# A 3x3 positional convolution: from point sums inside the normalization loop to band matrices in a stage of its own

## The chip, the cores and the metric

The kernel runs on one NeuronCore of one Trainium2 chip. The metric is device time of the whole program in microseconds (us), lower is better. An instruction trace of one execution stands beside the times.

## The reference, cut to what matters

An image `x` of 2 x 64 channels x 256 x 256 in float32 goes through two blocks (d = 0, 1) and then through a second layer that this change doesn't touch. A block begins with a depthwise 3x3 convolution that is added to the image, and goes on with a layer norm over the 64 channels, whose result feeds attention over windows:

```python
x = x + _conv(x, pos_w[i], pos_b[i], 1, groups=x.shape[1])   # 3x3, one filter per channel
y = x.transpose(0, 2, 3, 1)
y = y + _attn(_ln(y, ln1_g[i], ln1_b[i]), qkv_w[i], qkv_b[i], lepe_w[i], lepe_b[i], wo_w[i], wo_b[i])
y = y + _glu(_ln(y, ln2_g[i], ln2_b[i]), ...)
x = y.transpose(0, 3, 1, 2)
```

Inside `_attn` the values (`vimg`, a 64x64 product of the normalized image) also go through a depthwise 5x5 convolution ("lepe").

## The kernel before

A program runs in stages, one after the other, and each ends with a barrier and a clearing of semaphores. For each block d the stages are `weights` (folds the parameters), `positional`, `routing`, `attention`, `lepe`, `mixing` and `glu`; after both blocks comes `layer1`. DRAM tensors carry the image between stages: `IMG` (input), `X1` (image after the positional convolution), `XH` (normalized image), `V` (values), `POOL` (sums over 4x8 pixels).

In `positional`, `mixing` and `glu` the 128 partitions hold 64 channels of two neighbouring image rows ("row pairs"). An image n (of 2) has 128 row pairs; a strip is 8 of them (`SRP`), and there are 16 strips (`STRIPS`). A strip of one image is called a strip-image here; there are 32 per stage. It has 4 units of 2 row pairs, 512 columns each (`UNIT`, `COLS`), or 2 quads.

The positional convolution of `positional` works on quads with a minimal-filtering form along the width: GpSimd (`input_sums`, L532 to L535) makes four sums of neighbouring columns, TensorE makes four "points" of 512 columns from them with two matrices each (`point`, L632, matrices `posm` that `weights` builds at L323 to L338), and ScalarE and VectorE put even and odd columns together again (L697, L757, L758, L774, L750). In the same loop TensorE centres the image over channels (L655), forms variances from squares (L665), spreads the reciprocal deviations back over the channels by four transposes per unit (L676) and makes the values (L648). VectorE makes reciprocals (L762, L765), products (L780) and, once per strip-image, the sums for `POOL` (L735). SyncE issues all DMAs.

Each engine runs its own instruction list, in which work of several quads or units is interleaved by "lags": at(k) in a loop body is the quad or unit k steps back. `run_strips` sets SyncE's order: `load(s + 1, n)`, then `store(s, n)`, for n = 0, 1. So it issues the load of strip-image j + 3 only when all stores of strip-image j have been issued.

`lepe` (L1355 and around) already holds rows on the partitions: a partition is a row, 64 rows of a half image block for two parities of the row pair, and a depthwise filter is a band matrix per channel and column shift. It takes 32 steps of 4 channels, 5 matmuls of 512 columns per channel, with three input buffers; SyncE loads, ScalarE's queue stores. `mixing` (L1473 to L1551) runs the same normalization on units that `first_norm` of the change runs: centre, variance, spread, and one 128x128 product per unit.

Of the kernel before, what the change touches and what calls it, by code (L numbers as in the profile page):

```python
# [181 lines left out]
def layer0(nc, I, sem, sbt, pst, clear, c, IMG, X1, XH, V, AO, Y, X2, XH2, POOL, VS, RR):  # L182
# [4 lines left out]
    posm = sbt(ctx, "posm", [P, 2, 4, P])  # L187
    posb = sbt(ctx, "posb", [P, 1])
# [21 lines left out]
        r_loaded00 r_loaded01 r_loaded10 r_loaded11 row_stored0 row_stored1 row_stored2  # L210
        row_conv row_scaled row_ready middle_loaded middle_stored
# [19 lines left out]
def weights(nc, I, d, sbt, pst, clear, c, w_loaded, link, allsems,  # L231
            posm, posb, glum, gvm, wn, wt, wq, wkv, wv, wod, attb, fc2, fc2b, dwb):
# [5 lines left out]
    with ExitStack() as ph:  # L238
# [7 lines left out]
        posw = sbt(ph, "posw", [P, 3, 3])  # L246
        posp = sbt(ph, "posp", [P, 3, 4])
        posh = sbt(ph, "posh", [P, 3])
# [13 lines left out]
        with nc.Block() as load:  # L262
            @load.gpsimd
            def _(pool):
# [3 lines left out]
                pool.memset(posm[:, :, :, :], 0.0)  # L268
# [8 lines left out]
            def _(sp):  # L277
# [20 lines left out]
                for h in range(2):  # L298
                    hp = slice(64 * h, 64 * h + 64)
                    get(posw[hp, :, :].rearrange("c a b -> c (a b)"), I["pos_w"][d].rearrange("c o a b -> c (o a b)"))  # L300
                    get(posb[hp, :], column("pos_b"))
# [13 lines left out]
        with nc.Block() as fold:  # L315
            @fold.vector
            def _(dve):
                step = Link(nc, link, dve)
# [4 lines left out]
                step(nc.vector.tensor_scalar_add(posw[:, 1, 1:2], posw[:, 1, 1:2], 1.0))  # L323

                step(nc.vector.tensor_copy(posp[:, :, 0], posw[:, :, 0]))
                step(nc.vector.tensor_copy(posp[:, :, 3], posw[:, :, 2]))
                step(nc.vector.tensor_tensor(posh[:, :], posw[:, :, 0], posw[:, :, 2], ALU.add))
                step(nc.vector.tensor_scalar_mul(posh[:, :], posh[:, :], 0.5))
                for t, half in ((1, 0.5), (2, -0.5)):
                    step(nc.vector.scalar_tensor_tensor(posp[:, :, t], posw[:, :, 1], half, posh[:, :],  # L330
                                                        ALU.mult, ALU.add))
                for j in range(2):
                    hp = slice(64 * j, 64 * j + 64)
                    for g in range(2):
                        for par in range(2):
                            t = 2 * g + j - par
                            if 0 <= t < 3:
                                nc.vector.tensor_tensor(  # L338
                                    posm[hp, g, :, 64 * par:64 * par + 64],
                                    c("ident2")[hp, None, :].to_broadcast([64, 4, 64]),  # L340
                                    posp[hp, t, :, None].to_broadcast([64, 4, 64]), ALU.mult)
# [222 lines left out]
def positional(nc, d, sbt, pst, clear, c, S, allsems, posm, posb, wv, IMG, X1, XH, V, POOL):  # L564

    T = W // 2
    per_quad = dict(points_done=4, middle_ready=1, partial_ready=1, even_ready=1, x_ready=1, centred=2, squared=2,
                    var_done=1, sd_ready=1, rstd_ready=1, wide_ready=1, spread_done=2, factor_ready=2, xhat_ready=2, plus_ready=2, v_done=2, v_ready=2)
    clear(*allsems, start={**{S[k]: QBODY * v for k, v in per_quad.items()}, S["tiles_ready"]: N,
                           S["x_stored0"]: 16, S["x_stored1"]: 16,  # L570
                           S["out_stored0"]: 32, S["out_stored1"]: 32, S["v_stored0"]: 16, S["v_stored1"]: 16})
    with ExitStack() as ph:
        xs = sbt(ph, "p_xs", [P, N, SRP + 1, PADW])
        xd = sbt(ph, "p_xd", [P, N, 4, SRP + 1, T])
        middle = sbt(ph, "p_middle", [P, COLS])
        partial = sbt(ph, "p_partial", [P, 2, COLS])
        x1 = sbt(ph, "p_x1", [P, N, SRP, W])
        sq = sbt(ph, "p_sq", [P, 2, COLS])
        sd = sbt(ph, "p_sd", [P, 2, 4, 2])
        rstd = sbt(ph, "p_rstd", [P, 2, 4, 2])  # L580
        wide = sbt(ph, "p_wide", [P, 2, 4, 2, 64])
        factor = sbt(ph, "p_factor", [P, 2, COLS])
        xr = sbt(ph, "p_xr", [P, 2, COLS])
        xh = sbt(ph, "p_xh", [P, N, SRP, W])
        vo = sbt(ph, "p_v", [P, N, SRP, W])
        pooled = sbt(ph, "p_pool", [P, N, SRP // 4, W // 8])
        pa = pst(ph, "ps_a", [P, COLS])
        pb = pst(ph, "ps_b", [P, COLS])
        pd = pst(ph, "ps_d", [P, COLS])
        pc = pst(ph, "ps_c", [P, 2, COLS])  # L590
        pv = pst(ph, "ps_v", [P, 2, 4, 2])
        pf = pst(ph, "ps_f", [P, 2, COLS])
        with nc.Block() as border:
            @border.vector
            def _(dve):
                nc.vector.memset(xs[:, :, :, 0:2], 0.0)
                nc.vector.memset(xs[:, :, :, PADW - 2:PADW], 0.0)

        with nc.Block() as block:
            @block.sync  # L600
            def _(sp):
                def last(s, n):
                    return s * QBODY + n * QUADS + QUADS - 1

                def load(s, n):
                    sp.wait_ge(S["tiles_ready"], s * N + n + 1)
                    for j in range(2):
                        sp.dma_start(xs[64 * j:64 * j + 64, n, :, 2:2 + W],
                                     IMG[d][n, 64 - 64 * j:128 - 64 * j, bass.ds(s * SRP + j, SRP + 1), :]
                                     ).then_inc(S[f"in_loaded{n}"], 16)  # L610

                def store(s, n):
                    sp.wait_ge(S["x_ready"], past(last(s, n)))
                    sp.dma_start(X1[n, :, bass.ds(s * SRP, SRP), :], x1[:, n, :, :]).then_inc(S[f"x_stored{n}"], 16)
                    sp.wait_ge(S["plus_ready"], past(last(s, n), 2, 1))
                    sp.dma_start(XH[n, :, bass.ds(s * SRP + 1, SRP), :], xh[:, n, :, :]).then_inc(S[f"out_stored{n}"], 16)
                    sp.wait_ge(S["v_ready"], past(last(s, n), 2, 1))
                    sp.dma_start(V[n, :, bass.ds(s * SRP, SRP), :], vo[:, n, :, :]).then_inc(S[f"v_stored{n}"], 16)
                    sp.wait_ge(S["pooled_ready"], s * N + n + 1)
                    sp.dma_start(POOL[n, :, bass.ds(s * (SRP // 4), SRP // 4), :], pooled[:, n, :, :]).then_inc(S[f"out_stored{n}"], 16)  # L620

                run_strips(sp, load, store)
                for n in range(N):
                    sp.wait_ge(S[f"x_stored{n}"], 16 * (STRIPS + 1))
# [4 lines left out]
            def _(pe):  # L629
                def point(n, k, px, t):  # L630
                    for g in range(2):
                        mm = nc.tensor.matmul(px[:, :], posm[:, g, t, :], xd[:, n, t, 4 * k + g:4 * k + g + 4, :],  # L632
                                              start=(g == 0), stop=(g == 1))
                    mm.then_inc(S["points_done"], 1)

                def step(at):
                    if at(0):
                        s, n, k, q = at(0)
                        if k == 0:
                            pe.wait_ge(S["tiles_ready"], s * N + n + N + 1)  # L640
                        pe.wait_ge(S["middle_ready"], past(q - 1))
                        point(n, k, pa, 1)
                    if at(2):
                        _, n2, k2, q2 = at(2)
                        for h in range(2):
                            pe.wait_ge(S["plus_ready"], past(q2, 2, h))
                            pe.wait_ge(S["factor_ready"], past(q2, 2, h))
                            nc.tensor.matmul(pf[:, h, :], wv[:, :], rows(xh, n2, 2 * k2 + h), start=True, stop=True  # L648
                                             ).then_inc(S["v_done"], 1)
                    if at(1):  # L650
                        _, m, j, p = at(1)
                        pe.wait_ge(S["x_ready"], past(p))
                        for h in range(2):
                            pe.wait_ge(S["xhat_ready"], past(p - 1, 2, h))
                            nc.tensor.matmul(pc[:, h, :], c("center"), rows(x1, m, 2 * j + h), start=True, stop=True  # L655
                                             ).then_inc(S["centred"], 1)
# [1953 lines left out]
```

## Time and profile before

| | us |
|---|---|
| time, median of 3 runs | 13426.72 (13412.26 to 13433.42) |
| profiled execution | 13424.91 |
| its span, first to last instruction | 13423.1 |
| PE busy | 11985.0 (89%) |
| DVE / ACT / POOL busy | 7809.1 / 6245.2 / 3397.9 |
| DMA, mean | 112 GB/s |

Engines: PE is TensorE's matmuls, PEld its weight loads, DVE VectorE, ACT ScalarE, POOL GpSimd, SP SyncE; a q behind a name means that engine's instruction queue (a DMA that it issues). A float32 matmul stands in the trace as two MATMUL instructions. L12 is line 12 of the kernel before.

### The profile page before, as it was taken

What the parts mean: (1) busy time and instruction counts of PE and PEld (TensorE: products, weight loads), DVE (VectorE), ACT (ScalarE), POOL (GpSimd) and SP (SyncE); (2) the same over time, 40 slices, a digit from 0 to 9 for tenths busy, and PEclk for the clock granted to TensorE, in tenths of its full rate; (3) what the DMA queues carried; (4) which work ended last, traced back from release to release, by engine and by line L of the source; (5) the groups of instructions that cost most, each with busy time, mean ns of one, the idle gap of its engine ahead of it and who ended that gap; (6) DMA issues with size and microseconds to landing.
All of it is one profiled execution on the core that took longest, in us unless ns stands there. A gap on an engine that the chain in (4) does not pass through costs nothing. (4 is left out here: it accounts for less than half of the span.)

```text
span 13423.1 us, 177177 instructions
## 1 busy us (share of the span) xinstructions
PE 11985.0 (89%) x61006; PEld 6021.4 (45%) x61006; DVE 7809.1 (58%) x9701; ACT 6245.2 (47%) x8062; POOL 3397.9 (25%) x2078
## 2 busy tenths in 40 slices
PE   7989999899899899899998998998878887788878
PEld 4545444445533255455553454335335553255542
DVE  3445555424555544455553255553489997699992
ACT  2435555303422134355551043222478886688875
POOL 2320000000032233100000001321057773277760
PEclk9999999999999899999999999999989998899999
DMA  4542222497733255422226975333310001200006
GB/s 124 168 155 68 75 75 74 116 229 244 256 112 112 78 151 168 128 77 78 75 68 164 228 275 195 112 111 123 109 41 25 24 23 46 76 25 22 25 16 200
DMA packets 999952, 1500.22 MB, mean 112 GB/s; under 512 B 93424, under 2 KB 887088, under 8 KB 897200
## 3 DMA queue, kind: packets, MB, share of 16 engines
q1 hardware_dynamic: 931504, 1428.12, 35.6%
q10 hardware_dynamic: 68096, 67.12, 1.6%
q8 instruction: 256, 4.19, 0.1%
q14 instruction: 96, 0.79, 0.0%
HBM read 839.98 MB, written 655.10 MB: 111 GB/s over the span
## 5 line engine op out<-in xcount | busy, mean ns | idle before, releaser
L1197 DVE TENSOR_REDUCE a_mx<-ps_p 128x8 f32<-128x512 f32 x2048 | 1320.5, 687 | 1329.7 <-PE ps_p L1092 1329.5
L1161 ACT ACTIVATE a_pr<-ps_k 128x1024 f32<-128x1024 f32 x1024 | 1049.4, 1025 | 844.9 <-PE ps_k L1111 844.9
L1355 PE MATMUL ps_l<-l_v,l_band 128*128 128x512 f32 x2560 | 1109.1, 595 | 90.4 <-DMA l_v<-V 89.9
L1092 PE MATMUL ps_p<-a_kb,a_q 64*128 64x256 f32 x8192 | 1081.5, 383 | 89.6 <-issue 71.5
L1111 PE MATMUL ps_k<-a_qm,a_kb 64*128 64x512 f32 x4096 | 1138.8, 633 | 12.5 <-ACT a_pr L1161 12.5
L1092 PEld LDWEIGHTS ps_p<-a_kb,a_q 64*128 64x128 f32 x8192 | 797.1, 190 | 643.5 <-DVE a_mx L1197 311.0
L532 POOL TENSOR_TENSOR g_xd<-g_xs 128x1280 f32<-128x1280 f32 x64 | 149.5, 2337 | 3438.3 <-DMA g_x<-X 3438.3
L1670 ACT ACTIVATE g_ge<-g_xc,dwb 128x1024 f32<-128x1024 f32 x256 | 280.0, 1140 | 1548.4 <-DVE g_xc L1689 1548.3
L2568 DVE RECIPROCAL den<-den 128x512 f32<-128x512 f32 x256 | 854.9, 3339 | 3.0 <-ACT den L2495 3.0
L2575 DVE RECIPROCAL den<-den 128x512 f32<-128x512 f32 x256 | 853.8, 3335 | 0.0
L1508 ACT ACTIVATE x_sq<-ps_c 128x512 f32<-128x512 f32 x256 | 152.9, 597 | 1457.2 <-PE ps_c L1473 1457.2
L1355 PEld LDWEIGHTS ps_l<-l_v,l_band 128*128 128x128 f32 x2560 | 485.1, 190 | 714.5 <-issue 700.0
L2222 PE MATMUL ps_h<-xs,w1t 64*128 64x512 f32 x2560 | 727.0, 651 | 77.6 <-DMA xs<-IMG 72.1
L2513 POOL TENSOR_TENSOR z<-zz,z 128x1024 f32<-128x1024 f32 x256 | 638.7, 2495 | 360.9 <-ACT zz L2500 360.9
L2389 PE MATMUL ps_t<-cst,dh 128*128 128x128 f32 x2048 | 345.0, 321 | 389.2 <-ACT yt L2462 389.2
L2447 PEld LDWEIGHTS ps_e<-dt,xt 128*64 128x64 f32 x4096 | 541.0, 157 | 318.8 <-issue 162.9
L2529 POOL TENSOR_TENSOR gz<-g,z 128x1024 f32<-128x1024 f32 x256 | 604.1, 2360 | 283.7 <-ACT z L2472 283.6
L2447 PE MATMUL ps_e<-dt,xt 128*64 128x128 f32 x4096 | 577.5, 302 | 89.7 <-DVE dt L2572 86.5
L2517 POOL TENSOR_TENSOR gz<-gz,z 128x1024 f32<-128x1024 f32 x256 | 603.0, 2356 | 168.9 <-DVE gz L2578 158.7
L1386 DVE TENSOR_TENSOR l_a<-ps_l,l_a 128x512 f32<-128x512 f32 x256 | 176.9, 691 | 756.7 <-PE ps_l L1355 756.5
L1070 POOL TENSOR_TENSOR a_kb<-keys,cst 128x256 f32<-128x256 f32 x256 | 157.4, 615 | 1784.1 <-PE ps_k L1111 1581.4
L1111 PEld LDWEIGHTS ps_k<-a_qm,a_kb 64*128 64x128 f32 x4096 | 332.0, 186 | 609.9 <-ACT a_pr L1161 495.0
(364 smaller groups left out, 24907.0 us busy)
## 6 DMA issues: line engine op xcount, KB each, us to landing
xs<-IMG SPq DMA_DIRECT2D x192, 1024.0 KB, 4.9
AO<-a_ao SPq DMA_DIRECT2D x128, 1024.0 KB, 7.2
g_xs<-XH SPq DMA_DIRECT2D x64, 1280.0 KB, 6.1
X<-p_x SPq DMA_DIRECT2D x64, 1024.0 KB
XH<-p_xh SPq DMA_DIRECT2D x64, 1024.0 KB, 3.8
V<-p_v SPq DMA_DIRECT2D x64, 1024.0 KB, 3.8
a_xs<-XH SPq DMA_DIRECT2D x64, 1024.0 KB, 9.3
l_v<-V SPq DMA_DIRECT2D x256, 256.0 KB, 11.3
```

What stands on the lines that cost most here:

```text
L1092: mm = nc.tensor.matmul(pp[:, k, t, :], q[rows_of, i % 4, px], kb[rows_of, i % 4, :, :].rearrange("p h k -> p (h k)"), start=True, stop=True)
L1111: mm = nc.tensor.matmul(pk[:, k, :], kb[rows_of, i % 4, 2 * pair:2 * pair + 2, :].rearrange("p h k -> p (h k)"), qm[rows_of, i % 2, WPIX * ...
L1161: nc.scalar.activation(pr[:, h, pair, :, :], pk[:, :, :], ACT.Exp).then_inc(S["probs_ready"], 1)
L1197: ins = nc.vector.reduce_max(mx[:, i % 2, 2 * g:2 * g + 2, 4 * k:4 * k + 4, 8], pp[:, k, :, :].rearrange("p t (h k) -> p t h k", h=4), AX.X)
L1355: mm = nc.tensor.matmul(out, matrix(x), source(x), start=(x == 0), stop=(x == 4))
L2222: mm = nc.tensor.matmul(ph[:, par, :], w1t[hp, :], xs[hp, n, UNIT * k:UNIT * k + UNIT, :], start=True, stop=True)
L2447: nc.tensor.matmul(pe_[0:64, :], xt[:, r, b, par, :], dt[:, par, b, :], **ends)
L2513: nc.gpsimd.tensor_tensor(z[:, r, :, :], zz[:, r, :, :], z[:, r, :, :], ALU.mult).then_inc(S["tail_ready"], 1)
L2517: nc.gpsimd.tensor_tensor(gz[:, r, :, :], gz[:, r, :, :], z[:, r, :, :], ALU.add).then_inc(S["dgelu_ready"], 1)
L2529: nc.gpsimd.tensor_tensor(gz[:, i % RING, :, :], g[:, i % RING, :, :], z[:, i % RING, :, :], ALU.mult).then_inc(S["gz_ready"], 1)
L2568: nc.vector.reciprocal(den[:, r, 0, :], den[:, r, 0, :])
L2575: nc.vector.reciprocal(den[:, r, 1, :], den[:, r, 1, :]).then_inc(S["inverse_ready"], 1)
```

## The change

The stage `positional` is replaced by two. `position` holds image rows on the partitions, as `lepe` does: per channel one band matrix for each of the three column shifts (made on the host by `position_bands`, 16 groups of 4 channels), 512 output columns (both images). A step is 4 channels of one half of the rows (`BLOCKS` = 2); there are 32 steps, and two extra convolutions for the two rows where the halves meet. VectorE adds the bias and the image in place, and ScalarE's queue stores to `X1`. `first_norm` then loads `X1` again and does normalization, values and pooling on units of 512 columns. In `weights` the loads of the filter and bias, their preparation and the matrices `posm` go; so does `input_sums` for this stage. The body of `positional` (removed whole) stands in the listing above.

The diff's core, with the lines that are added and the context; lines that are only "..." mark what is left out:

```diff
         weights(nc, I, d, sbt, pst, clear, c, w_loaded, link, allsems,
-                posm, posb, glum, gvm, wn, wt, wq, wkv, wv, wod, attb, fc2, fc2b, dwb)
-        positional(nc, d, sbt, pst, clear, c, S, allsems, posm, posb, wv, IMG, X1, XH, V, POOL)
+                glum, gvm, wn, wt, wq, wkv, wv, wod, attb, fc2, fc2b, dwb)
+        position(nc, I, d, sbt, pst, clear, S, allsems, IMG, X1)
+        first_norm(nc, sbt, pst, clear, c, S, allsems, wv, X1, XH, V, POOL)
...
+def position(nc, I, d, sbt, pst, clear, S, allsems, IMG, X1):
+    GROUPS = C // PCH
+    STEPS_P = GROUPS * BLOCKS
+    CHANNELS = STEPS_P * PCH
+    PADDED = W + 4
+    BUFS = 4
+    clear(*allsems)
     with ExitStack() as ph:
...
+                def load(i):
+                    g, b = divmod(i, BLOCKS)
+                    if b == 0:
+                        if g >= 2:
+                            sp.wait_ge(S["row_conv"], PCH * BLOCKS * (g - 1))
+                        sp.dma_start(band[:, g % 2, :, :, :].rearrange("p c x m -> p (c x m)"), I["pos_bands"][d, g]
+                                     ).then_inc(S[f"band_loaded{g % 2}"], 16)
+                    if i >= BUFS:
+                        sp.wait_ge(S[f"row_stored{i % BUFS}"], 64 * (i // BUFS))
+                    for h in range(2):
+                        for n in range(N):
+                            ch = 64 * h + PCH * g
+                            sp.dma_start(vt[64 * h:64 * h + 64, i % BUFS, :, n, 2:2 + W],
+                                         IMG[d][n, ch:ch + PCH, 1 + BROWS * b:1 + BROWS * b + BROWS, :].rearrange("c r w -> r c w")
+                                         ).then_inc(S[f"v_loaded{i % BUFS}"], 16)
...
+                for i in range(STEPS_P):
+                    load(i)
+                    if i == STEPS_P // 2:
+                        load_middle()
...
+            @block.tensor
+            def _(pe):
+                def conv(t, out, matrix, source):
+                    if t >= 8:
+                        pe.wait_ge(S["row_ready"], t - 8 + 1)
+                    for x in range(3):
+                        mm = nc.tensor.matmul(out, matrix(x), source(x), start=(x == 0), stop=(x == 2))
+                    mm.then_inc(S["row_conv"], 1)
+                for i in range(STEPS_P):
+                    g, b = divmod(i, BLOCKS)
+                    if b == 0:
+                        pe.wait_ge(S[f"band_loaded{g % 2}"], 16 * (g // 2) + 16)
+                    pe.wait_ge(S[f"v_loaded{i % BUFS}"], 64 * (i // BUFS) + 64)
+                    for ch in range(PCH):
+                        t = PCH * i + ch
+                        conv(t, px[:, t % 8, :, :], lambda x: band[:, g % 2, ch, x, :],
+                             lambda x: vt[:, i % BUFS, ch, :, 1 + x:1 + x + W])
+                pe.wait_ge(S["middle_loaded"], 16 * 17)
+                for q in range(2):
+                    t = CHANNELS + q
+                    conv(t, px[0:64, t % 8, :, :], lambda x: bandm[:, q, x, :], lambda x: vm[:, q, :, 1 + x:1 + x + W])
...
+            @block.vector
+            def _(dve):
+                dve.wait_ge(S["bias_loaded"], 16)
+                for i in range(STEPS_P):
+                    g, b = divmod(i, BLOCKS)
+                    dve.wait_ge(S[f"v_loaded{i % BUFS}"], 64 * (i // BUFS) + 64)
+                    for ch in range(PCH):
+                        t = PCH * i + ch
+                        at = PCH * g + ch
+                        dve.wait_ge(S["row_conv"], t + 1)
+                        here = vt[:, i % BUFS, ch, :, 2:2 + W]
+                        nc.vector.scalar_tensor_tensor(here, px[:, t % 8, :, :], bias[:, at:at + 1], here, ALU.add, ALU.add
+                                                       ).then_inc(S["row_ready"], 1)
...
+            @block.scalar
+            def _(act):
+                for i in range(STEPS_P):
+                    g, b = divmod(i, BLOCKS)
+                    act.wait_ge(S["row_ready"], PCH * i + PCH)
+                    for h in range(2):
+                        r0, r1 = edges(h, b)
+                        for n in range(N):
+                            ch = 64 * h + PCH * g
+                            act.dma_start(X1[n, ch:ch + PCH, BROWS * b + r0:BROWS * b + r1, :].rearrange("c r w -> r c w"),
+                                          vt[64 * h + r0:64 * h + r1, i % BUFS, :, n, 2:2 + W]
+                                          ).then_inc(S[f"row_stored{i % BUFS}"], 16)
...
+def first_norm(nc, sbt, pst, clear, c, S, allsems, wv, X1, XH, V, POOL):
+    per_unit = "centred squared var_done sd_ready rstd_ready wide_ready spread_done factor_ready xhat_ready plus_ready v_done v_ready"
+    clear(*allsems, start={**{S[k]: BODY for k in per_unit.split()},
+                           S["out_stored0"]: 32, S["out_stored1"]: 32, S["v_stored0"]: 16, S["v_stored1"]: 16})
...
+            @block.sync
+            def _(sp):
                 def load(s, n):
+                    sp.wait_ge(S["centred"], since(s * BODY + n * UNITS - BODY + UNITS - 1))
+                    sp.dma_start(x1[:, n, :, :], X1[n, :, bass.ds(s * SRP, SRP), :]).then_inc(S[f"in_loaded{n}"], 16)
                 def store(s, n):
+                    last = first_unit(s, n) + UNITS - 1
+                    sp.wait_ge(S["plus_ready"], since(last))
                     sp.dma_start(XH[n, :, bass.ds(s * SRP + 1, SRP), :], xh[:, n, :, :]).then_inc(S[f"out_stored{n}"], 16)
+                    sp.wait_ge(S["pooled_ready"], s * N + n + 1)
+                    sp.dma_start(POOL[n, :, bass.ds(s * (SRP // 4), SRP // 4), :], pooled[:, n, :, :]
+                                 ).then_inc(S[f"out_stored{n}"], 16)
+                    sp.wait_ge(S["v_ready"], since(last))
                     sp.dma_start(V[n, :, bass.ds(s * SRP, SRP), :], vo[:, n, :, :]).then_inc(S[f"v_stored{n}"], 16)
                 run_strips(sp, load, store)
...
             @block.tensor
             def _(pe):
                 def step(at):
                     if at(0):
+                        s, n, k, u = at(0)
                         if k == 0:
+                            pe.wait_ge(S[f"in_loaded{n}"], s * 16 + 16)
+                        pe.wait_ge(S["xhat_ready"], since(u - 4))
+                        nc.tensor.matmul(pc[:, k, :], c("center"), rows(x1, n, k), start=True, stop=True
+                                         ).then_inc(S["centred"], 1)
+                    if at(4):
+                        _, n, k, u = at(4)
+                        pe.wait_ge(S["plus_ready"], since(u))
+                        pe.wait_ge(S["v_ready"], since(u - 2))
+                        nc.tensor.matmul(pw[:, k % 2, :], wv[:, :], rows(xh, n, k), start=True, stop=True
+                                         ).then_inc(S["v_done"], 1)
                     if at(2):
+                        _, n, k, u = at(2)
+                        pe.wait_ge(S["wide_ready"], since(u))
+                        pe.wait_ge(S["factor_ready"], since(u - 1))
+                        for b in range(4):
+                            mm = nc.tensor.transpose(pf[:, P * b:P * b + P],
+                                                     wide[:, k % 2, b, :, :].rearrange("p a c -> p (a c)"), c("ident"))
+                        mm.then_inc(S["spread_done"], 1)
                     if at(1):
+                        _, n, k, u = at(1)
+                        pe.wait_ge(S["squared"], since(u))
+                        pe.wait_ge(S["sd_ready"], since(u - 1))
+                        for b in range(4):
+                            mm = nc.tensor.matmul(pv[:, b, :], sq[:, k % 2, P * b:P * b + P], c("halves"),
+                                                  start=True, stop=True)
                         mm.then_inc(S["var_done"], 1)
+                in_steps(pe, 4, step)
...
                 def step(at):
                     if at(0):
+                        _, n, k, u = at(0)
+                        act.wait_ge(S["var_done"], since(u - 2))
+                        act.wait_ge(S["centred"], since(u))
+                        nc.scalar.activation(sq[:, k % 2, :], pc[:, k, :], ACT.Square).then_inc(S["squared"], 1)
+                    if at(3):
+                        s, n, k, u = at(3)
                         if k == 0:
                             act.wait_ge(S[f"out_stored{n}"], s * 32 + 32)
+                            act.wait_ge(S["v_done"], since(u - BODY + UNITS - 1))
+                        act.wait_ge(S["xhat_ready"], since(u))
+                        nc.scalar.add(rows(xh, n, k), as_rows(xr[:, k % 2, :]), 1.0).then_inc(S["plus_ready"], 1)
+                    if at(2):
+                        _, n, k, u = at(2)
+                        act.wait_ge(S["xhat_ready"], since(u - 2))
+                        act.wait_ge(S["spread_done"], since(u))
+                        nc.scalar.copy(factor[:, k % 2, :], pf[:, :]).then_inc(S["factor_ready"], 1)
+                    if at(1):
+                        _, n, k, u = at(1)
+                        act.wait_ge(S["rstd_ready"], since(u - 2))
+                        act.wait_ge(S["var_done"], since(u))
+                        nc.scalar.activation(sd[:, k % 2, :, :], pv[:, :, :], ACT.Sqrt, bias=c("eps")).then_inc(S["sd_ready"], 1)
+                in_steps(act, 3, step)
...
                 def step(at):
+                    if at(4):
+                        s, n, k, u = at(4)
+                        if k == 0:
+                            dve.wait_ge(S[f"v_stored{n}"], s * 16 + 16)
+                        dve.wait_ge(S["v_done"], since(u))
+                        nc.vector.tensor_copy(rows(vo, n, k), as_rows(pw[:, k % 2, :])).then_inc(S["v_ready"], 1)
+                    if at(2):
+                        _, n, k, u = at(2)
+                        dve.wait_ge(S["plus_ready"], since(u - 2))
+                        dve.wait_ge(S["factor_ready"], since(u))
+                        nc.vector.tensor_tensor(xr[:, k % 2, :], pc[:, k, :], factor[:, k % 2, :], ALU.mult
+                                                ).then_inc(S["xhat_ready"], 1)
                     if at(1):
+                        _, n, k, u = at(1)
+                        dve.wait_ge(S["sd_ready"], since(u))
+                        nc.vector.reciprocal(rstd[:, k % 2, :, :], sd[:, k % 2, :, :]).then_inc(S["rstd_ready"], 1)
+                        dve.wait_ge(S["spread_done"], since(u - 2))
+                        dve.wait_ge(S["rstd_ready"], since(u))
+                        nc.vector.tensor_copy(wide[:, k % 2, :, :, :].rearrange("p b a c -> p (b a) c"),
+                                              rstd[:, k % 2, :, :].rearrange("p b a -> p (b a)")[:, :, None].to_broadcast([P, 8, 64])
                                               ).then_inc(S["wide_ready"], 1)
+                    if at(5) and at(5)[2] == UNITS - 1:
+                        pool_rows(*at(5)[:2])
+                in_steps(dve, 5, step)
...
```

## Rows read from the trace of the kernel before

**Rows 1.** Stretches: bounds, length, busy PE, PEld, DVE, ACT, POOL; PE clock, DMA share, GB/s.
```profile
77.00:947.00 870.00, 836.26 (x3072) 460.32 (x3072) 383.26 (x578) 346.93 (x641) 267.04 (x128) 0.99 0.52 160
2573.00:3177.00 604.00, 571.69 (x1320) 247.73 (x1320) 164.06 (x165) 0.00 (x0) 0.00 (x0) 0.97 0.91 213
```

**Rows 2.** Timeline of PE in `positional`: start, length, engine, line, operation.
```profile
887.04 1.88 PE L632 MATMUL ps_b<-p_xd,posm 128*128 128x512 f32 x4
...
893.13 1.88 PE L632 MATMUL ps_b<-p_xd,posm 128*128 128x512 f32 x4
894.85 1.88 PE L632 MATMUL ps_a<-p_xd,posm 128*128 128x512 f32 x4
...
900.00 1.88 PE L632 MATMUL ps_b<-p_xd,posm 128*128 128x512 f32 x4
```

**Rows 3.** Timeline, first instruction and last store of `positional`, d = 0.
```profile
77.17 0.09 DVE L596 MEMSET p_xs<- 128x36 f32 x1 [8.81 <-PEq L127]
...
936.76 0.43 SPq L620 DMA_DIRECT2D POOL<-p_pool  x1
```

**Rows 4.** Timeline of `weights`, d = 0: a filter load, first and last step of `posm`.
```profile
24.06 0.47 SPq L281 DMA_DIRECT2D posw<-in_L_conv_pos_w  x1
...
38.82 0.14 DVE L323 TENSOR_SCALAR posw<-posw 128x1 f32<-128x1 f32 x1
...
40.20 2.20 DVE L338 TENSOR_TENSOR posm<-cst,posp 64x256 f32<-64x256 f32 x6
```

**Rows 5.** Timeline of `lepe`, d = 0: first matmul, steady stretch, last matmuls, next stage.
```profile
2584.10 56.48 PE L1355 MATMUL ps_l<-l_v,l_band 128*128 128x512 f32 x126 [38.59 <-DMA l_v<-V]
...
2699.67 60.70 PE L1355 MATMUL ps_l<-l_v,l_band 128*128 128x512 f32 x141
...
3149.65 13.04 PE L1355 MATMUL ps_l<-l_vm,l_bandm 128*64 128x512 f32 x30
...
3177.06 0.33 SPq L1452 DMA_DIRECT2D x_y<-Y  x1
```

**Rows 6.** DMA view, 2600 to 3140 us: queues (packets, MB, share), issues; SP's waits.
```profile
q1 hardware_dynamic: 74750, 89.13, 76.8%
q10 hardware_dynamic: 32364, 32.00, 18.5%
...
Y<-l_a ACTq DMA_DIRECT2D x124, 252.0 KB
...
l_v<-V SPq DMA_DIRECT2D x116, 256.0 KB, 11.5
...
SPq L1320 <- DMA Y<-l_a: 185.5, 18, 18.9
```

**Rows 7.** Timeline of `mixing`: one unit on PE and DVE; the stage's last store.
```profile
3301.15 1.10 PE L1473 MATMUL ps_c<-x_x,cst 128*128 128x512 f32 x2
3301.28 0.69 DVE L1543 TENSOR_TENSOR x_xr<-ps_c,x_factor 128x512 f32<-128x512 f32 x1 [0.43 <-ACT x_factor L1519]
...
3302.95 0.60 PE L1487 MATMUL ps_f<-cst,x_wide 128*128 128x128 f32 x4
...
3304.20 1.10 PE L1473 MATMUL ps_c<-x_x,cst 128*128 128x512 f32 x2
...
3305.23 0.43 DVE L1551 COPY x_wide<-x_rstd 128x512 f32<-128x512 f32 x1
...
3589.06 0.33 SPq L1459 DMA_DIRECT2D XH<-x_xh  x1
```

**Rows 8.** Pool sums of `positional`; SP in `mixing`; landings there (issues, KB, median us).
```profile
920.70 2.34 DVE L735 TENSOR_REDUCE p_pool<-p_xh 128x32 f32<-128x1024 f32 x2
...
3309.68 0.36 SPq L1459 DMA_DIRECT2D XH<-x_xh  x1
3310.29 0.35 SPq L1452 DMA_DIRECT2D x_y<-Y  x1
...
x_y<-Y SPq DMA_DIRECT2D x30, 1024.0 KB, 6.7
x_x<-X SPq DMA_DIRECT2D x30, 1024.0 KB, 9.6
```

More of the change, by code:

```diff
@@ L322, in _ @@
                                         dw[:, :, None].to_broadcast([P, 9, P]), ALU.mult)
[L323 to L341, printed above, removed]
         with nc.Block() as turn:
@@ L561, in past @@
     return (q + QBODY) * of + k + 1
[L564 to L571, printed above, removed]
-    with ExitStack() as ph:
[L573 to L592, printed above, removed]
@@ new lines, with position_bands @@
+BLOCKS = 2
+BROWS = RP // BLOCKS
+PCH = 4
+def position_bands(pos_w):
+    k = np.asarray(pos_w).reshape(D, C, 3, 3)
+    groups = C // PCH
+    main = np.zeros((D, groups, 2, BROWS, PCH, 3, 2, BROWS), np.float32)
+    middle = np.zeros((D, 2, 2, 32, 2, 3, 2, 32), np.float32)
+    grouped, halves = k.reshape(D, groups, PCH, 3, 3), k.reshape(D, 2, 32, 3, 3)
+    for h in range(2):
+        for ho in range(2):
+            for dy in range(3):
+                apart = dy - 1 - (h - ho)
+                if apart % 2:
+                    continue
+                for r in range(BROWS):
+                    ro = r - apart // 2
+                    if 0 <= ro < BROWS:
+                        main[:, :, h, r, :, :, ho, ro] = grouped[:, :, :, dy, :]
+        for r in range(2):
+            for o in range(2):
+                dy = 2 * r + h - (o + 1) + 1
+                if 0 <= dy < 3:
+                    for ch in range(32):
+                        middle[:, h, r, ch, :, :, o, ch] = halves[:, :, ch, dy, :]
+    return (main.reshape(D, groups, P, PCH * 3 * P), middle.reshape(D, P, 2 * 3 * 64))
@@ new lines, in _ @@
+            @block.vector
[11 more added lines that the diff above has]
+                                                       ).then_inc(S["row_ready"], 1)
+                dve.wait_ge(S["middle_loaded"], 16 * 17)
+                for q in range(2):
+                    t = CHANNELS + q
+                    dve.wait_ge(S["row_conv"], t + 1)
+                    nc.vector.scalar_tensor_tensor(am[:, q, :, :], px[0:64, t % 8, :, :], biasm[:, q:q + 1], am[:, q, :, :],
+                                                   ALU.add, ALU.add).then_inc(S["row_ready"], 1)
@@ L629, in _ @@
             def _(pe):
[L630 to L634, printed above, removed]
                 def step(at):
                     if at(0):
-                        s, n, k, q = at(0)
+                        s, n, k, u = at(0)
@@ L639, in step @@
                         if k == 0:
-                            pe.wait_ge(S["tiles_ready"], s * N + n + N + 1)
-                        pe.wait_ge(S["middle_ready"], past(q - 1))
-                        point(n, k, pa, 1)
-                    if at(2):
[L644 to L649, printed above, removed]
@@ L650, in step @@
-                    if at(1):
[L651 to L656, printed above, removed]
-                    if at(0):
-                        pe.wait_ge(S["x_ready"], past(q - 1))
-                        point(n, k, pb, 2)
@@ L660, in step @@
-                    if at(1):
-                        pe.wait_ge(S["sd_ready"], past(p - 1))
-                        for h in range(2):
-                            pe.wait_ge(S["squared"], past(p, 2, h))
-                            for b in range(4):
-                                mm = nc.tensor.matmul(pv[:, h, b, :], sq[:, h, P * b:P * b + P], c("halves"),
-                                                      start=True, stop=True)
-                        mm.then_inc(S["var_done"], 1)
@@ L721, in step @@
+                        act.wait_ge(S["var_done"], since(u - 2))
[3 more added lines that the diff above has]
+                        s, n, k, u = at(3)
                         if k == 0:
                             act.wait_ge(S[f"out_stored{n}"], s * 32 + 32)
-                        for h in range(2):
-                            act.wait_ge(S["xhat_ready"], past(q, 2, h))
-                            nc.scalar.add(rows(xh, n, 2 * k + h), as_rows(xr[:, h, :]), 1.0).then_inc(S["plus_ready"], 1)
@@ L2599 @@
             f"in_{name}", a.shape, _mybir.dt.from_np(a.dtype), kind="ExternalInput").ap()
-    for name, a in zip(("bands", "bands_m"), bands(inputs["L0_conv_lepe_w"])):
+    for name, a in zip(("bands", "bands_m", "pos_bands", "pos_bands_m"),
+                       bands(inputs["L0_conv_lepe_w"]) + position_bands(inputs["L0_conv_pos_w"])):
         arrays[f"in_{name}"] = a
```

181 lines of the change are left out of this document (65 added, 116 removed).

## The prediction

> **What bounds the kernel now.** The program is a row of stages, so only the stages that the change touches matter. I read the busy times by stretch first: in `positional` PE is busy 836 of 870 us, while DVE, ACT and POOL each stay under 384 and DMA is at 0.52 [rows 1]. PE binds. The PE timeline then gives the beat: the same instruction returns after 900.00 - 887.04 = 12.96 us, one quad, with PE never idle between; 64 quads are 829 us of the stage's 936.76 + 0.43 - 77.17 = 860.0 us [rows 2, 3]. One point takes 894.85 - 893.13 = 1.72 us, so the four points of a quad are 6.88 us, 53% of the beat [rows 2]. Block d = 1 has the same beat.
>
> **Part 1, what goes.** With `posm` its preparation in `weights` goes: DVE from 38.82 to 42.40, 3.6 us in a chain of dependent steps, and four short loads of about 0.5 us each in SP's list, 2 us [rows 4]. Nothing hides them, as the stage is all waiting: -5.6 us per block. The sums on POOL lay beside PE; their loss gives only the shorter start that is counted in part 2.
>
> **Part 2, `position`.** It has the form of `lepe`, so `lepe` prices it. A steady pass is 60.70 / 141 = 0.4305 us [rows 5]; a channel is 3 matmuls of two passes, 2.583 us; 128 channels are 330.6 us (10.33 per step) and the two of the middle rows 5.2. `lepe` itself takes 1320 x 0.4305 = 568.3 us of passes but lasts 3149.65 + 13.04 - 2584.10 = 578.6 [rows 1, 5]: 10.3 us of slow start and of stalls, which I add once: 346.1. Before the first matmul `lepe` needs 2584.10 - 2573 = 11.1 us [rows 1, 5]; the first band matrix here is 0.5 MB shorter, 8 to 11 us, I take 10. From its last matmul to the next stage's first DMA it needs 3177.06 - 3162.69 = 14.4 [rows 5]; with four closing stores for eight, 12 to 14.4, I take 13. DVE adds 128x512 once per channel, about 0.7 us as in `mixing` [rows 7], beside 2.58 of PE: hidden. ACT only issues stores.
>
> This holds only if DMA keeps up, and here a buffer is loaded, convolved in place, stored, and only then loaded again: SP's load of step i waits for the stores of step i - 4, and behind it in SP's list stand the next band and loads, for which PE waits. In `lepe` four loads are issued over 2 us and land after 11.5; SP's 18 waits for stores average 185.5 / 18 = 10.3 us, the longest 18.9 [rows 6]. The round is 13.5 + 10.3 + 1 + 10.3 = 35 us, at worst 44; four buffers give 4 x 10.33 = 41.3. So mostly covered, and uncovered it is 44 / 4 = 11.0 us a step. Bytes: 33.6 MB in, 33.3 out and 12.6 of bands in 331 us are 240 GB/s, against (89.13 + 32.00) / 540 = 224 in `lepe` at a 95% share [rows 6]; stores are the cheap half (49 ns a packet: 0.185 x 16 x 540 / 32364; loads 89, by the same sum [rows 6]). I keep 346.1, bounds 346 to 367. `position`: 10 + 346.1 + 13 = 369.
>
> **Part 3, `first_norm`.** PE does per unit what `mixing` does (a 128x128 product, centring, four transposes, eight small matmul passes), in the same order: 3304.20 - 3301.15 = 3.05 us [rows 7]. New beside it is the pooling, 2.34 us of DVE per strip-image [rows 8]. DVE's chain: from the centring's start to the spread-out reciprocals 3305.23 + 0.43 - 3301.15 = 4.5 us, so pooling ends at 6.85; copy, product, reciprocal and spreading (0.7 + 0.7 + 0.2 + 0.4, estimates from the DVE rows) then end near 8.9, while the transposes that wait for them would start at 2 x 3.05 + (3302.95 - 3301.15) = 7.9 [rows 7, 8]. About 1 us is lost per strip-image: PE's own beat is 4 x 3.05 + 0.95 = 13.15 us.
>
> But a load is tied to the pooling. SP's list puts the load of strip-image j + 3 behind the stores of j, and the POOL store waits for DVE's pooling, which comes in the loop body of j + 2's first unit. Behind that waiting SP instruction stand the V store and this load; PE's first centring of j + 3 waits for the load. From the first centring of j + 2: 6.85 to the end of pooling, 0.1 to SP, 0.6 to the V store, 0.6 to 0.9 to the load (the step from the XH store to the next load is 3310.29 - 3309.68 = 0.61), then the landing. In `mixing` a load of 1 MB that follows a store of 1 MB at this distance lands after 6.7 us, the one behind it after 9.6 [rows 8]. I take 6.6, since nothing follows at once. The beat becomes 6.85 + 0.1 + 0.6 + 0.7 + 6.6 + 0.05 = 14.9 us, more than 13.15. `mixing` in all: 3589.06 + 0.33 - 3177.06 = 412.3, that is 128 x 3.05 plus 21.9 of start and end [rows 5, 7]. `first_norm`: 32 x 14.9 + 21.9 - 5 (the first three strip-images are not tied) = 494 us. Bounds: 13.15 (load hidden) gives 443, 17.9 (landing 9.6) gives 590.
>
> **Sum.** Per block 369 + 494 = 863 for 860, and -5.6 in `weights`: -3 us, so -6 for both. From the profiled execution's own 13424.91 (its span is 13423.1) that is 13419; the median of the runs is 1.8 higher. What PE gains in matmuls, the second pass over X1, one more stage change and the tied load take back.
>
> **Rivals.** (a) The load is hidden: were it to land 1.75 us sooner than in my sum, 4.85 us after its issue, PE would bind at 13.15 and the block would gain 51 us more: 13419 - 102 = 13317. For it: V's store is ahead of the load by only 0.7 us, and the two go in opposite directions. Against it: 6.7 in just that place in `mixing` [rows 8].
>
> (b) Slower: `position` runs at 11.0 us a step instead of 10.33, 21 us more per block, 13462. Mechanism: stores of 63 rows. In `lepe` 32,364 packets for 124 stores are 261 each, 252 of data and nine more [rows 6]: nine engines, where two of four stores here have 63 rows and the others 64. An engine of the nine then has per step 64 load, 4 band and 32 + 56 store packets, 68 x 0.089 + 88 x 0.049 = 10.4 us, or 11.0 if the tiny packets in the mean are taken off. It decides from about 10.9 a step, where the sum passes 0.2%. Against it: the same sum for `lepe` (64 + 64 + 8 load and 4 band packets, 4 x 28 of stores) is 140 x 0.089 + 112 x 0.049 = 17.9 us, and its step of 20 matmuls is 17.2 and PE-bound. The Trainium skill ("DMA: Bandwidth & Descriptors", section on why a DMA increments its semaphore by 16 and not by 1) says that a copy is spread over the largest number of engines up to 16 that divides the outer sizes of both sides, so 9 for 63 rows; the trace agrees with its nine extra packets, and by that rule the time is this rival's if the two queues of an engine don't overlap.
>
> (c) Slower: the load in `first_norm` lands later, between 6.6 and the 9.6 of the second load in `mixing`, say 8.1: 1.5 x 32 = 48 us per block, 13515. It passes 0.2% from a landing of 7.1 on. For it: stores of XH, POOL and V of neighbouring strip-images crowd one queue; against: only 3 MB move per 15 us here, 4 MB per 12.2 in `mixing`.
>
> That the change doesn't do what it says is not seen: the products are those of the reference.
>
> **How the numbers follow.** The forecast has 0.44 and its own range is 13375 to 13465; (a) 0.26, (b) 0.15, (c) 0.15. A measurement of this kernel can tell about 0.2%, 27 us, from no change, so faster is under 13400 and slower over 13454. Faster: 0.26 from (a) and 0.09 from the forecast's low end, 0.35. Slower: 0.10 of (b), 0.14 of (c), 0.04 of the forecast: 0.28. Same: 0.37. The range reaches from a little under (a) to (c): 13300 to 13520.
>
> **What would show it.** In the new profile: `position` from its first memset to the first DMA of `first_norm` 369 us, PE passes 0.43 us without gaps; over 385 means (b). In `first_norm` the centring of each strip-image's first unit waits on the DMA of X1 about 1.8 us, 14.9 us apart; no such wait means (a), and the transposes then wait for DVE once per strip-image. I am wrong as a whole if ACT, not DVE or the load, ends PE's waits, or if PE's clock, 0.99 in `positional` and 0.97 in `lepe` [rows 1], falls under the new waits.

## The result: slower by 1.15%, with PE waiting in `first_norm`

The changed kernel takes 13580.45 us (median; 13572.57 to 13589.90) beside 13430.07 us of the kernel before: a ratio of 1.0115, 95% interval 1.0097 to 1.0132. The forecast was 13419 us, in a range of 13300 to 13520. The profiled execution has a span of 13574.6 us.

The stretches of block d = 0 (bounds, length, busy PE, PEld, DVE, ACT, POOL; PE clock, DMA share, GB/s), in the changed kernel: `position`, then `first_norm`.

```profile
70.00:433.00 363.00, 337.92 (x780) 146.58 (x780) 97.63 (x130) 0.00 (x0) 0.00 (x0) 0.97 0.83 223
433.00:1027.00 594.00, 479.28 (x2048) 298.97 (x2048) 312.44 (x576) 255.90 (x513) 0.00 (x0) 0.84 0.50 171
```

They stand where one row of 870 us stood [rows 1]. In `position` PE is busy nearly throughout at a clock of 0.97. In `first_norm` PE is idle for 115 us, and its mean clock is 0.84. Neither was so in `positional`.

The timeline at the borders of the two stages (start, length, engine, line, operation):

```profile
69.67 0.18 DVE L590 MEMSET p_x<- 128x64 f32 x2 [7.17 <-PEq L127]
83.00 332.62 PE L648 MATMUL ps_p<-p_x,p_band 128*128 128x512 f32 x768 [28.29 <-DMA p_x<-in_x]
...
415.55 5.37 PE L648 MATMUL ps_p<-p_xm,p_bandm 128*64 128x512 f32 x12
433.35 17.41 SPq L736 DMA_DIRECT2D n_x<-X  x3
...
1014.22 0.43 SPq L746 DMA_DIRECT2D V<-n_v  x1
1026.49 0.82 SPq L890 DMA_DIRECT2D r_sums<-POOL  x2
```

`weights` ends 77.17 - 69.67 = 7.5 us sooner [rows 3]. `position` lasts 433.35 - 69.67 = 363.7 us, `first_norm` 1014.65 - 433.35 = 581.3 us to its last store. Together 945.0 us stand for 860.0, so a block loses 85.0 us in these two stages and gains 7.5 in `weights`: 155 us for two such blocks, where the medians differ by 150.

Who waits for whom in `first_norm` (433 to 1027 us: waiting engine and line, what it waits for, us in total, times, longest):

```profile
PE ps_c L761 <- DMA n_x<-X: 95.2, 30, 17.0
...
SPq L743 <- DVE n_pool L822: 448.2, 32, 16.2
```

The first row is the forecast's mechanism: PE's centring waits for the load of `X1`, once per strip-image (the 17.0 is the stage's start; the other 29 average 78.2 / 29 = 2.7 us, where 1.8 were forecast). The last row is its cause: SP stands at the POOL store, waiting for DVE's pooling, 32 times.

One beat of `first_norm` (from the first centring of one strip-image to that of the next), timeline of PE, then of DVE, of ACT and of SP in the same stretch:

```profile
914.35 2.07 PE L761 MATMUL ps_c<-n_x,cst 128*128 128x512 f32 x2 [2.60 <-DMA n_x<-X]
...
917.78 0.60 PE L774 MATMUL ps_f<-cst,n_wide 128*128 128x128 f32 x4
...
919.03 1.10 PE L761 MATMUL ps_c<-n_x,cst 128*128 128x512 f32 x2
...
932.32 1.22 PE L761 MATMUL ps_c<-n_x,cst 128*128 128x512 f32 x1 [3.20 <-DMA n_x<-X]
```

```profile
910.56 0.69 DVE L833 COPY n_v<-ps_w 128x512 f32<-128x512 f32 x1 [0.44 <-PE ps_w L767]
...
920.40 2.34 DVE L822 TENSOR_REDUCE n_pool<-n_xh 128x32 f32<-128x1024 f32 x2
...
923.25 0.68 DVE L838 TENSOR_TENSOR n_xr<-ps_c,n_factor 128x512 f32<-128x512 f32 x1
```

```profile
923.97 0.63 ACT L802 ACTIVATE n_xh<-n_xr 128x512 f32<-128x512 f32 x1 [0.15 <-DVE n_xr L838]
```

```profile
922.90 0.33 SPq L743 DMA_DIRECT2D POOL<-n_pool  x1
923.42 0.33 SPq L746 DMA_DIRECT2D V<-n_v  x1
924.29 0.35 SPq L736 DMA_DIRECT2D n_x<-X  x1
924.94 1.02 SPq L741 DMA_DIRECT2D XH<-n_xh  x1
```

The loop closes: centring 914.35, pooling done 922.74 (8.39 us), load issued 924.29 (1.55), next centring 932.32 (8.03). The beat is 17.97 us here. Over the stage it is 17.93, by the first and the last of 28 beats:

```profile
484.22 2.08 PE L761 MATMUL ps_c<-n_x,cst 128*128 128x512 f32 x2 [4.18 <-DMA n_x<-X]
...
986.28 2.07 PE L761 MATMUL ps_c<-n_x,cst 128*128 128x512 f32 x2 [2.89 <-DMA n_x<-X]
```

Two things are to be seen. Behind the wait the same centring takes 2.07 us that takes 1.10 five us later. And the load goes out between two other transfers of 1 MB. V of the strip-image that was pooled is 0.87 us ahead: its last values were copied by 910.56 + 0.69 = 911.25, and it stood in SP's list behind the wait for the pooling. XH of the next strip-image is 0.65 us behind: its last unit falls due only at 923.97 + 0.63 = 924.60, just after the load is issued, because the product for it (923.25) stands in DVE's list behind the pooling. So the end of one pooling sets off all three. The load lands after 7.8 us in the median (DMA view, 500 to 800 us: issues, KB, us to landing):

```profile
n_x<-X SPq DMA_DIRECT2D x17, 1024.0 KB, 7.8
```

The stretches behind the wait (columns as above) show why the centring is slow:

```profile
914.35:918.00 3.65, 3.65 (x7) 1.62 (x8) 0.00 (x0) 1.12 (x2) 0.00 (x0) 0.55 0.41 173
918.00:923.00 5.00, 5.00 (x30) 3.53 (x29) 4.43 (x7) 2.82 (x6) 0.00 (x0) 1.00 0.00 0
```

After 2.6 us without work PE comes back at a granted clock of 0.55, near the lower of its two levels (1.2 GHz), and then has the upper one (2.4 GHz) again. In some beats it stays low for longer, as in the stretch from 502.28 us, behind a wait of 3.26:

```profile
502.28:506.00 3.72, 3.72 (x5) 1.55 (x6) 0.00 (x0) 1.12 (x2) 0.00 (x0) 0.50 0.31 132
506.00:510.00 4.00, 4.00 (x15) 3.08 (x14) 2.54 (x5) 0.85 (x2) 0.00 (x0) 0.50 0.00 0
```

In that beat the centring, the pooling, the load and the XH store are:

```profile
502.28 2.07 PE L761 MATMUL ps_c<-n_x,cst 128*128 128x512 f32 x2 [3.26 <-DMA n_x<-X]
509.39 2.34 DVE L822 TENSOR_REDUCE n_pool<-n_xh 128x32 f32<-128x1024 f32 x2
512.99 0.35 SPq L736 DMA_DIRECT2D n_x<-X  x1
515.30 0.33 SPq L741 DMA_DIRECT2D XH<-n_xh  x1
```

The pooling ends 9.45 us after the centring, not 8.39, and the XH store goes out 2.31 us behind the load, not 0.65. Of the 29 tied loads 21 have XH 0.65 to 0.76 us behind and eight 1.81 to 2.35; all land after 7.6 to 8.0 us but the first (9.4). In the beat first shown, the transposes start 917.78 - 914.35 = 3.43 us after the centring; in `mixing`, without a wait, it was 1.80 [rows 7].

### The profile page after: what moved, and what is told of

The parts are those of the page before. It is cut to its first block and busy times, and to the rows that moved or that the text cites. A ratio compares the mean times of both kernels' runs of the same rounds, so it can differ in the third digit from the quotient of the medians.

```text
span 13574.6 us, 176023 instructions
## 1 busy us (share of the span) xinstructions
PE 11934.8 (88%) x60518; PEld 5982.1 (44%) x60518; DVE 7863.4 (58%) x9939; ACT 6066.6 (45%) x7806; POOL 2864.7 (21%) x1820
## 5 line engine op out<-in xcount | busy, mean ns | idle before, releaser
L648 PE MATMUL ps_p<-p_x,p_band 128*128 128x512 f32 x1536 | 664.6, 594 | 56.7 <-DMA p_x<-IMG 28.4
L2513 PEld LDWEIGHTS ps_e<-dt,xt 128*64 128x64 f32 x4096 | 534.9, 156 | 337.9 <-issue 168.8
L795 ACT ACTIVATE n_sq<-ps_c 128x512 f32<-128x512 f32 x256 | 152.9, 597 | 1157.7 <-PE ps_c L761 1157.7
```

What stands on the lines that cost most here:

```text
L648: mm = nc.tensor.matmul(out, matrix(x), source(x), start=(x == 0), stop=(x == 2))
L2513: nc.tensor.matmul(pe_[0:64, :], xt[:, r, b, par, :], dt[:, par, b, :], **ends)
```

## The experiments

The question was why the beat is 17.93 us and not 14.9, and whether the two-stage form is slow by itself. All experiments start from the changed kernel. The edits are given in short form, as the order of the calls and not word for word. The stage time given for each is from the first DMA of `first_norm` to the first of `routing` (d = 0); in the changed kernel it is 1026.49 - 433.35 = 593.1 us.

### e1: the POOL store behind the load

```diff
-    load(s + 1, n)
-    store(s, n)              # XH, wait for pooling, POOL, V
+    load(s + 1, n)
+    store_pool(s - 1 + n, 1 - n)   # wait for the pooling of the strip-image before
+    store(s, n)              # XH, V
```

> Edit: in first_norm SP's list puts the POOL store of a strip-image behind the next load instead of ahead of it, and the V store ahead of both; the work is the same. Theory (the load is tied to DVE's pooling, and the loop centring - pooling - load - centring sets the beat of 17.97 us): the load goes out before the centring of the strip-image ahead of it, PE's waits on DMA of n_x vanish, the beat falls to the 13.15 us of PE's own work, first_norm goes from 593 us to about 443, and the kernel from 13580 to about 13280 us. Rival (three transfers of 1 MB per strip-image crowd the queue, and a load lands late wherever it stands): waits on n_x of 2 us and more remain in each strip-image, the beat stays over 17 us, the time over 13540.

Measured: 13283.23 us, ratio to the kernel before 0.9893 (0.9876 to 0.9909); stage 444.3 us. The waits of PE from 440 to 850 us, the stretch 500 to 800 us, and the DMA view there (issues, KB, median us to landing):

```profile
PE ps_f L794 <- DVE n_wide L866: 17.7, 30, 1.5
```

```profile
500.00:800.00 300.00, 287.09 (x1486) 187.36 (x1484) 222.69 (x416) 184.63 (x370) 0.00 (x0) 1.00 0.64 245
```

```profile
n_x<-X SPq DMA_DIRECT2D x23, 1024.0 KB, 6.2
```

SP's timeline shows what stands around one load:

```profile
711.44 0.33 SPq L741 DMA_DIRECT2D V<-n_v  x1
712.31 0.35 SPq L736 DMA_DIRECT2D n_x<-X  x1
...
720.43 0.33 SPq L750 DMA_DIRECT2D XH<-n_xh  x1
```

No wait for the load is left, the clock is 1.00, and only the stall of the spreading remains. The theory holds and the rival falls: the queue carries all three transfers at 245 GB/s. The load still has a V store of 1 MB ahead of it, at the same distance as before the edit (0.87 us), but XH goes out only 8.1 us behind, when the load has landed: it lands after 6.2 us instead of 7.8. So XH behind the load is worth about 1.6 us of landing (the POOL store, which moved too, is 32 KB). So the two-stage form is faster than the kernel before, by 1.1%, once one store stands elsewhere in a list.

### e2: the V store behind the load

```diff
-    load(s + 1, n)
-    store(s, n)                 # XH, wait for pooling, POOL, V
+    load(s + 1, n)
+    store_v(s - 1 + n, 1 - n)   # V of the strip-image before
+    store(s, n)                 # XH, wait for pooling, POOL
```

> Edit: the load stays behind the POOL store, but the V store of 1 MB goes behind the load. Theory (the load lands after 7.7 us because V is 0.6 us ahead of it): landing falls to about 5.5 us and the load goes out 0.55 us sooner, beat 17.97 - 2.2 - 0.55 = 15.2 us, the kernel at 13580 - 2.75 x 64 = about 13404. Rival (the landing belongs to the load itself or to the XH store right behind it): landing stays near 7.7, beat 17.4, the kernel at about 13545.

Measured: 13355.43 us, 0.9947 (0.9930 to 0.9963); stage 482.6 us. The waits of PE, the stretch, and the DMA view, as above:

```profile
PE ps_c L781 <- DMA n_x<-X: 23.0, 26, 1.3
```

```profile
500.00:800.00 300.00, 269.67 (x1359) 174.58 (x1356) 204.79 (x382) 168.74 (x340) 0.00 (x0) 0.99 0.66 223
```

```profile
n_x<-X SPq DMA_DIRECT2D x21, 1024.0 KB, 6.3
```

Faster than the theory said, though the landing fell only to 6.3 and not to 5.5 us. The expectation had kept the slow products in the loop. But the waits shrank to 23.0 / 26 = 0.9 us, at most 1.3, and the clock stayed at 0.99. So two savings came together: about 1.5 of landing and 0.5 of issue, and the 1.6 of the clock. The rival fell as well: a landing near 7.7 belongs neither to the load alone nor to XH alone.

### e3: extra products in the wait

```diff
-    if k == 0: wait for in_loaded
-    wait for xhat_ready
+    wait for xhat_ready
+    if k == 0:
+        3 x matmul(pc[:, k], center, wv repeated four times)   # overwritten by the centring
+        wait for in_loaded
```

> Edit: ahead of PE's wait for the load of a strip-image PE runs three extra 128x512 products into the bank that the centring overwrites, about 2.8 us; the rest is unchanged. Theory (the granted clock falls in the wait, so centring and values behind it take 3.4 us instead of 1.8, and this lies in the loop): granted clock near 1.0 behind the wait, centring to end of pooling 6.85 instead of 8.4 us, beat 16.35, the kernel at 13580 - 1.6 x 64 = about 13476. Rival (the slow products only use up time in which PE would wait anyway): beat 17.97 or, where the extra products outlast the wait, longer; the kernel at 13580 or above.

Measured: 13480.33 us, 1.0038 (1.0023 to 1.0052) beside the kernel before, that is 100 us less than the changed kernel; stage 538.7 us. The stretch 500 to 800 us, the DMA view there, and PE's timeline around one wait:

```profile
500.00:800.00 300.00, 284.84 (x1304) 170.31 (x1303) 180.60 (x338) 149.01 (x298) 0.00 (x0) 1.00 0.57 196
```

```profile
n_x<-X SPq DMA_DIRECT2D x19, 1024.0 KB, 7.8
```

```profile
707.86 2.82 PE L761 MATMUL ps_c<-wv,cst 128*128 128x512 f32 x6
710.86 1.13 PE L764 MATMUL ps_c<-n_x,cst 128*128 128x512 f32 x2 [0.18 <-DMA n_x<-X]
...
712.68 0.60 PE L777 MATMUL ps_f<-cst,n_wide 128*128 128x128 f32 x4
...
727.02 1.13 PE L764 MATMUL ps_c<-n_x,cst 128*128 128x512 f32 x2 [0.31 <-DMA n_x<-X]
```

More work, less time: the clock is 1.00. The transposes start 1.82 us after the centring again, and the beat is 727.02 - 710.86 = 16.16 us. The stage lost (593.1 - 538.7) / 32 = 1.7 us per strip-image. The fall of the clock thus lies in the loop: it doesn't use up waiting time, it delays the pooling and with it the next load. The rival falls. The landing is still 7.8 us, so e3 also shows what the landing costs alone: 16.16 is 1.26 us over the forecast's 14.9, and the landing is 1.2 over its 6.6.

### e6: the same tie, but no neighbours

```diff
-    store(s, n)                 # XH, wait for pooling, POOL, V
+    store(s, n)                 # V, XH, wait for pooling, POOL
```

> Edit: in first_norm the V store of a strip-image goes to the front of its stores (V, XH, POOL, then the load); the load stays behind the POOL store, so it is tied to the pooling as in the changed kernel, but no transfer of 1 MB is issued right ahead of it or right behind it. Theory (the tie costs only because V and XH stretch the landing to 7.7 us and the wait lowers the clock): the load lands in about 4.8 us, the loop is 6.85 + 0.1 + 0.5 + 4.8 = 12.3 us, shorter than PE's 13.0, PE's waits on n_x vanish, first_norm 444 us, the kernel at about 13283. Rival (the landing stays at the 6.2 us that it had with one neighbour): beat 6.85 + 0.1 + 0.5 + 6.25 = 13.7 us, waits of 0.7 us, the kernel at about 13328.

Measured: 13290.68 us, 0.9895 (0.9879 to 0.9912); stage 446.8 us. PE's waits, the DMA view, the timeline of PE and DVE, and SP's:

```profile
PE ps_f L774 <- DVE n_wide L846: 16.7, 30, 0.6
```

```profile
n_x<-X SPq DMA_DIRECT2D x23, 1024.0 KB, 4.6
```

```profile
699.61 1.10 PE L761 MATMUL ps_c<-n_x,cst 128*128 128x512 f32 x2
703.96 2.34 DVE L822 TENSOR_REDUCE n_pool<-n_xh 128x32 f32<-128x1024 f32 x2
```

```profile
706.47 0.33 SPq L745 DMA_DIRECT2D POOL<-n_pool  x1
707.05 0.35 SPq L736 DMA_DIRECT2D n_x<-X  x1
712.35 0.33 SPq L741 DMA_DIRECT2D V<-n_v  x1
```

The load is still issued right behind the POOL store, after the pooling; the tie is whole. But V now waits for the last values of its strip-image and goes out 5.3 us after the load, and XH stays behind V. Alone, the load lands in 4.6 us and the waits are gone: the loop of 6.7 + 0.75 + 4.6 = 12.05 us is shorter than PE's own beat of 13.0. The rival (6.2 us with any neighbour) falls.

### e4: e1 with the pooling in two halves

```diff
-    at(5), last unit of a strip-image:  reduce rows 0-3 and 4-7    # 2.34 us
+    at(5), second unit:  reduce rows 0-3
+    at(5), fourth unit:  reduce rows 4-7
```

> Edit: the order of e1 (POOL store behind the load), and the pooling of a strip-image as two pieces of 1.17 us in two units instead of 2.34 us in one. Theory (the stall of 0.8 us per strip-image that is left comes from the 2.34 us in one unit; half of it fits beside PE's work of a unit): PE's waits on n_wide vanish, beat 4 x 3.05 = 12.2 instead of 13.0, first_norm about 418 us, the kernel at 13283 - 0.8 x 64 = about 13232. Rival (each half stalls the spreading by itself, or ACT is late next): beat stays at 13.0, the kernel at 13283.

Measured: 13238.70 us, 0.9859 (0.9842 to 0.9875), the fastest of all; stage 422.0 us. The stretch 500 to 800 us:

```profile
500.00:800.00 300.00, 300.00 (x1575) 201.08 (x1575) 238.08 (x443) 193.51 (x394) 0.00 (x0) 1.00 0.69 261
```

PE is busy for all of the 300.00 us. (444.3 - 422.0) / 32 = 0.7 us per strip-image went, where 0.8 were expected. The rival falls: one half fits into DVE's slack of a unit, the whole didn't.

### e5: `position` with three buffers

```diff
-    BUFS = 4
+    BUFS = 3
```

> Edit: position with three buffers instead of four; first_norm unchanged. Theory (load, convolution, store and load again share a buffer, in a round that I had put at 35 us): a step takes 35 / 3 = 11.7 us instead of 10.3, position goes from 364 to about 408 us, the kernel from 13580 to about 13668. Rival (stores land so soon that even three buffers cover them): position stays at 364 us within 4, the kernel at 13580.

Measured, in one execution: 13646.03 us. `position` takes 466.53 - 69.44 = 397.1 us from its first memset to the first DMA of `first_norm`. PE's timeline, its first stretch and the last, and SP's waits for stores from 70 to 440 us:

```profile
82.94 43.95 PE L648 MATMUL ps_p<-p_x,p_band 128*128 128x512 f32 x96 [28.45 <-DMA p_x<-in_x]
...
448.73 5.37 PE L648 MATMUL ps_p<-p_xm,p_bandm 128*64 128x512 f32 x12
```

```profile
SPq L610 <- DMA X<-p_x: 206.1, 27, 22.6
```

The 32 steps take 448.73 - 82.94 = 365.8 us, 11.43 each on average. If the buffers bind throughout, the round of a buffer is 3 x 11.43 = 34.3 us, where 35 had been put. With four buffers a step took (415.55 - 83.00) / 32 = 10.39 us, which is PE's own time: its row above has no gap in 768 passes. The theory holds in kind: the cover that was "mostly" there with four buffers (41.3 us against 35) is gone with three. In size it is too large: `position` lost 397.1 - 363.7 = 33.4 us, where 44 were expected.

## Why the prediction was wrong, point by point

**`weights`: right in kind, short in size.** -7.5 us for -5.6.

**`position`: right.** 363.7 us for 369. The start was 13.3 us for 10, the matmuls 415.55 + 5.37 - 83.00 = 337.9 for 346.1 (the stalls taken over from `lepe` mostly didn't come), the end 433.35 - 420.92 = 12.4 for 13. Rival (b), 11.0 us a step from 63-row stores, fell: 10.39. Its packet count was right. The row of ScalarE's queue in this stage:

```profile
q10 hardware_dynamic: 34432, 33.56, 32.7%
```

is 64 x (256 + 16) + 64 x (252 + 9) + 4 x (64 + 16), sixteen extra packets for a store of 64 rows and nine for one of 63. One extra packet for each engine that takes part, and so nine for 63 rows, is what the Trainium skill has ("DMA: Bandwidth & Descriptors", section on why a DMA increments its semaphore by 16 and not by 1). What fell is the step of 11.0 us. The rival's other sum, 10.4, is no longer than PE's own step, so no run shows whether the packets of both queues on one of the nine engines add up to a bound.

**`first_norm`: the mechanism right, two terms of the sum too small.** PE's own beat was put at 13.15 us and is 13.0 (e1 and e6, mean step from load to load), with the stall of the spreading where it was said to be. The tied load sets the beat, as said. But the stage took 581.3 us for 494. Two terms of the loop failed, the larger one that of the clock.

- *The landing, 6.6 us "since nothing follows at once": it was 7.8.* The step that failed is the list of what stands behind the waiting SP instruction. It named V and the load; XH of the next strip-image stands there too, and falls due 0.3 to 2.2 us after the load, set off by the same pooling. With V ahead and XH behind, the load lands after 7.8 us; with only V ahead 6.2 (e1), close to the 6.6 of the sum; with both behind 6.3 (e2); alone 4.6 (e6). The row taken from `mixing` [rows 8] had neighbours of its own, which the sum didn't compare.
- *From the centring to the end of the pooling, 6.85 us: it was 8.2 to 8.5, in some beats 9.45.* The step that failed is the price of PE's work behind the wait. The figure was taken from a stretch of `mixing` in which PE never waits [rows 7], and used in a sum that itself puts a wait ahead of the centring. The prediction named a fall of PE's clock as what would make it wrong "as a whole" but gave it no price. e3 gives it: 1.7 us per strip-image, 100 us in all.

Their sum is 1.35 to 2.6 of the clock and about 1.2 of the landing, 2.55 to 3.8 us a beat; the mean is 17.93 - 14.9 = 3.0, and 3.0 for each of the 29 strip-images that are tied make the 87 us that are missing (581.3 - 494).

**The range.** The step itself had an upper bound of 17.9 us a beat (590 us), and 17.93 came. That they agree is luck: the bound was put up from a landing of 9.6 us alone, where the landing was 7.8 and the slower clock made up the rest. The bound was left out of the range; with it the range would have held the time, but not for its reason. Rival (c) was half right: it named the crowding by stores of XH, POOL and V, and its landing of 8.1 us is near the 7.8. It put nothing for the clock and so stopped at 13515.

**Rival (a), the load hidden, 13317:** true of kernels with the same work in another order, 13283 (e1) and 13291 (e6). Its condition, "4.85 us after its issue", is met in e6 (4.6), and its sum comes out within 26 us there.

## What to carry to other kernels

Where one queue's list holds a wait, write down everything behind it, not only up to the transfer that matters, and for each when it falls due: here V had been due for 12 us, and XH fell due just behind the load, since the event that ended the wait set it off as well. A loop that goes through a wait of an engine must be priced with that engine as it comes out of the wait, since its slower start can feed the wait again (1.7 us per strip-image here). Before a form is given up as slower, look whether one store can stand elsewhere in the list: here it was worth 297 us, twice the loss, and splitting one long step on a side engine another 45.

## What the runs showed of the hardware that was not expected

- Waits of 2.7 us on average, once per 17.93 us, brought the granted clock behind them to 0.55 in one beat and to 0.50 for 7.7 us in another, and to 0.84 over the stage; waits of 0.9 us on average, at most 1.3, left it at 0.99 (500 to 800 us of e2), though behind two of these waits, of 1.13 and 1.26 us, it was 0.76 (522.95 to 530 us) and 0.79 (749.01 to 757 us). Three extra products in the wait kept it at 1.00 (500 to 800 us of e3).
- The same load of 1 MB on the same queue lands after 4.6 us alone (e6), 6.2 with a store of 1 MB up to 0.9 us ahead (e1), 6.3 with two such stores 0.5 to 1.3 us behind (e2), and 7.8 with one ahead and one behind (the changed kernel). So stores issued behind the load delay it too, and one that came 2.3 us behind left the landing at 7.8 as one 0.65 us behind did. Why they do is not shown.
